# A new table of places for the side steps of two attentions, and a bias added in PSUM

## Chip, cores and metric

The kernel runs on one core of one Trainium2 chip. The metric is the device time of one execution in microseconds, as the median of several runs. A profile of one further execution gives the rows below; its span runs from the first to the last instruction.

## What is computed

Two transformer layers over x of 8 x 512 x 128, each an attention and a mixture of experts with the same expert weights:

```
x = x + attn_a(layernorm(x))   # 16 heads of 8, rotary, causal softmax
x = x + experts(layernorm(x))  # 8 experts of 512 hidden, the best 2 of each token, gated
x = x + attn_b(layernorm(x))   # log map of the input, exp map of q and k, softmax of -(q.k - qt*kt)
x = x + experts(layernorm(x))

# the end of attn_b:
out = out.transpose(0, 2, 1, 3).reshape(b, t, d)
return out @ wo_w.T + wo_b
```

## The kernel before

The program has four stages in a row: attention "a", experts, attention "b", experts. An attention takes the eight sequences (batches) one after the other. A sequence has four tiles of 128 tokens; its 16 heads are worked in four groups of four, two groups to a half.

A batch passes over the scores twice. A score unit (`score_unit`, line 1388) is a product of queries and keys into one of three PSUM banks, and VectorE takes the negated row maxima from it (`maximum`, line 1208); b has 32 of them per half, a has 22, and one more unit turns the maxima round. VectorE splits those into three bf16 parts, and SyncE carries them by DMA into the stacked query rows (`max_rows`, line 473). Then a probability unit (`prob_unit`, line 1406) computes the transposed scores with the maximum already subtracted, into one of two PSUM banks; ScalarE takes the exponential (line 698), 32 per half; and `weighted_sum` (line 1422) multiplies by the values, once for four exponentials. The score units run half a batch ahead of the probability units: in the first half of iteration b stand the scores of the second half of batch b, in the second half those of the first half of batch b + 1.

Between these units stand the side steps, for three other batches at a time:

- for batch b - 1 (`post`, `places`): transpose and divide (oT0 to oT3), transpose again (onormT), project (oproj, line 1460), add to x (line 1075; in b the bias too, line 1079), second layer norm (rstd2, norm2T), copy (rec), router logits, best two experts and their weights (logits, rexp), place in the expert's list (rank); GpSimd then scatters the tokens into the lists (line 609);
- for batch b + 2 (`prep`): transposed normalised input (normT), projections (proj0 to proj3 in a, proj0 and proj1 in b), in a the rotation, in b the exp map (square, root, sinh) and four transposes (hypT0 to hypT3). When these are done GpSimd splits the result into three bf16 parts by four or three instructions (`split`, lines 356 to 362), and SyncE writes the parts to DRAM and reads them back as stacks (`write_parts`, `stack`). In b the first part is a cast by ScalarE (line 769);
- for batch b + 3 (`norm`): statistics, reciprocal root by a power on GpSimd (line 561), in b the log map (rows, rstd, nc, ln; lines 922 to 957), and four instructions that normalise (line 889).

`PLACE` gives each side step a number from 0 to 2: the part in front of the point is the half, the fraction the position in it. `order` sorts for each engine the units and the steps by position; probabilities are spread over 0 to 1 of a half, scores over 0 to 0.86, and VectorE's steps stand 0.03 later than TensorE's, ScalarE's 0.015. The sorted list is the order of that engine's instructions, and every engine works strictly in its own order. On VectorE a step begins at its place; what follows it up to the next named step goes out in pieces, one or two after each score unit (`PIECES`), and what is left by the next step's place goes out there at once:

```python
        lag = 0.0 if eng == "act" and name in ACT_FIRST else LAG[eng]
        items.append((min(p + lag, 1.0), ("side", name)))
```

The orders of SyncE's and GpSimd's queues are written out by hand, one `batch` function each. The middle batches of an attention are two turns of a loop of two batches; batches 0, 5, 6 and 7 stand on their own. Batches 6 and 7 prepare no other batch, and batch 5 prepares one but has no norm for a later one.

## Time and profile before

| | us |
|---|---|
| median of 3 runs | 1667.45 |
| lowest and highest run | 1666.82, 1670.15 |
| the profiled execution | 1668.29 |
| its span | 1666.3 |
| attention a, first to last exponential | 77.9 to 530.0 |
| attention b, first to last exponential | 845.5 to 1446.5 |

The profiled execution is 2.0 us longer than its span. Its rows are compared with its own time; 0.8 us lie between it and the median.

### The profile page before, as it was taken

The page shows a single profiled execution, that of the slowest core. Times are in us where ns is not written, and L with a number is a line of the kernel's source. Part 1 is how long each engine was busy: PE and PEld are TensorE (multiplying, and loading weights), DVE is VectorE, ACT ScalarE, POOL GpSimd, SP SyncE. Part 2 cuts the span into 40 slices and gives each one's busy share as a digit, 9 for nine tenths or more (in the row PEclk, how much of TensorE's full clock was granted, in tenths as well). Part 3 has the DMA queues.
Part 4 walks back from the last instruction along what each step waited for, and adds up shares of the span by engine and source line. Part 5 has one row for each costly group of instructions (what it writes and reads, how often), then busy time and mean ns, then how long its engine had stood idle before and what let it go on. Part 6 is the DMA issues. An engine that isn't in the chain of part 4 may idle for free.

```text
span 1666.3 us, 32299 instructions
## 1 busy us (share of the span) xinstructions
PE 1229.4 (74%) x8800; PEld 699.5 (42%) x8913; DVE 1150.1 (69%) x3236; ACT 781.9 (47%) x1814; POOL 502.9 (30%) x465
## 2 busy tenths in 40 slices
PE   2588888889887199942467778787878788629993
PEld 1244444445443199941122323232323222219993
DVE  5676786787773566634778788878888788256764
ACT  0155555455555044412256666566666566504441
POOL 3210322322222245532423233424341401224551
PEclk9899999999998599965679999889999999959996
DMA  3321202202200278811220202121211210027885
GB/s 120 106 116 61 89 25 74 92 22 73 92 15 15 90 205 243 247 56 59 65 75 23 80 28 87 43 71 33 81 51 51 62 40 15 14 90 213 244 250 157
DMA packets 114820, 148.79 MB, mean 89 GB/s; under 512 B 17256, under 2 KB 84080, under 8 KB 114525
## 3 DMA queue, kind: packets, MB, share of 16 engines
q1 hardware_dynamic: 85256, 82.75, 15.8%
q10 hardware_dynamic: 20736, 47.49, 10.6%
q0 software_dynamic: 8704, 17.06, 2.9%
q8 instruction: 59, 0.97, 0.3%
q14 instruction: 65, 0.52, 0.1%
HBM read 99.69 MB, written 48.07 MB: 89 GB/s over the span
## 4 chain that ended last, share of the span: by engine, by line
PE 50%; DVE 20%; issue 11%; ACT 9%; DMA 4%; SPq 2%; ACTq 1%; POOL 1%; DVEq 0%; another core or an unknown queue 0%; POOLq 0%
PE ps L1583 8%; PE ps L1422 8%; PE ps L1596 8%; PE ps L1406 7%; PE ps L1388 6%; DVE negmax L1208 5%; ACT shared L698 4%; DMA stacks<-maxparts 2%; PE ps L1448 2%; PE ps L1509 2%; PE ps L1391 1%; SPq L473 1%; PE ps L1409 1%; DVE xn L889 1%; ACT oT L706 1%
## 5 line engine op out<-in xcount | busy, mean ns | idle before, releaser
L1208 DVE TENSOR_REDUCE negmax<-ps 128x1 f32<-128x512 f32 (+3 forms) x864 | 551.1, 662 | 208.7 <-PE ps L1391 113.8
L698 ACT ACTIVATE shared<-ps 128x512 f32<-128x512 f32 (+3 forms) x1024 | 500.7, 519 | 407.7 <-PE ps L1409 211.6
L1388 PE MATMUL ps<-stacks 128*128 128x512 bf16 (+3 forms) x969 | 322.6, 360 | 108.2 <-DVE negmax L1208 67.6
L1406 PE MATMUL ps<-stacks 128*128 128x512 bf16 (+3 forms) x967 | 335.6, 359 | 90.2 <-ACT shared L698 61.4
L1422 PE MATMUL ps<-shared,vones 128*16 128x512 f32 (+3 forms) x2048 | 241.7, 545 | 5.1 <-ACT oT L706 1.6
L1388 PEld LDWEIGHTS ps<-stacks 128*128 128x128 bf16 x1024 | 103.0, 101 | 305.0 <-DVE negmax L1208 204.0
L1406 PEld LDWEIGHTS ps<-stacks 128*128 128x128 bf16 x1024 | 101.5, 100 | 263.1 <-ACT shared L698 198.6
L609 POOL DMA_INDIRECT expert_lists<-rec_out,slots x128 | 126.6, 989 | 243.4 <-DVE rec_out L1174 208.4
L669 POOL DMA_INDIRECT expert_rows<-shared,row_ids x144 | 141.1, 980 | 177.0 <-DVE shared L1330 153.5
L1583 PE MATMUL ps<-shared 128*128 128x128 f32 x1152 | 158.0, 282 | 14.3 <-ACT shared L810 14.3
L815 ACT ACTIVATE shared<-ps,shared 128x128 f32<-128x128 f32 x288 | 89.9, 363 | 164.9 <-PE ps L1583 148.1
L1596 PE MATMUL ps<-w,shared 128*128 x1152 | 155.1, 279 | 0.0
L1583 PEld LDWEIGHTS ps<-shared 128*128 128x128 f32 x1152 | 145.0, 198 | 16.0 <-ACT shared L810 16.0
L1596 PEld LDWEIGHTS ps<-w,shared 128*128 128x128 f32 x1152 | 143.2, 195 | 0.1
L1317 DVE TENSOR_SCALAR shared<-ps,shared 128x128 f32<-128x128 f32 x288 | 87.8, 346 | 68.3 <-PE ps L1583 67.2
L561 POOL TENSOR_TENSOR rstd<-var_eps,neghalf 128x4 f32<-128x4 f32 x32 | 32.9, 1032 | 325.3 <-DVE var_eps L886 316.0
L1409 PE MATMUL ps<-cbf 128*128 128x128 bf16 x512 | 109.4, 224 | 6.3 <-DMA stacks<-maxparts 4.5
L1391 PE MATMUL ps<-cbf 128*128 128x128 bf16 x512 | 102.9, 227 | 3.0 <-issue 1.8
L1327 DVE TENSOR_TENSOR shared<-ps,shared 128x128 f32<-128x128 f32 x144 | 42.0, 291 | 49.9 <-PE ps L1596 49.9
L1575 PE MATMUL ps<-const,shared 128*128 128x128 f32 x144 | 40.5, 281 | 42.7 <-DMA shared<-expert_lists 21.7
L810 ACT COPY shared<-ps 128x128 f32<-128x128 f32 x144 | 38.4, 267 | 58.3 <-issue 56.0
L1422 PEld LDWEIGHTS ps<-shared,vones 128*16 128x16 f32 x2048 | 34.3, 95 | 72.3 <-issue 53.3
(190 smaller groups left out, 1479.5 us busy)
## 6 DMA issues: line engine op xcount, KB each, us to landing
shared<-in_wstream ACTq DMA_DIRECT2D x144, 322.0 KB
part_blocks<-parts SPq DMA_DIRECT2D x96, 144.0 KB
stacks<-part_blocks SPq DMA_DIRECT2D x64, 216.0 KB
part_blocks<-parts SPq DMA_DIRECT2D x96, 128.0 KB
stacks<-part_blocks SPq DMA_DIRECT2D x64, 192.0 KB
shared<-expert_lists SPq DMA_DIRECT2D x144, 66.0 KB
ystage<-expert_rows SPq DMA_DIRECT2D x16, 256.0 KB, 5.3
shared<-expert_rows SPq DMA_DIRECT2D x16, 256.0 KB
```

The source lines that it names most:

```text
L609: nc.gpsimd.indirect_dma_start(list_dram[:, :], IndirectOffsetOnAxis(slots[:, k, t:t + 1], 0), rec_out[:, t, k, :], None).then_inc(s["scat ...
L669: nc.gpsimd.indirect_dma_start(y_dram[:, :], IndirectOffsetOnAxis(row_ids[:, k % 4:k % 4 + 1], 0), yrow[:, k % 4, :], None, bounds_check=T ...
L698: nc.scalar.activation(probs[:, quad % 4, h, 0:w], ps[:, SBANKS + i % EBANKS, 0:w], ACT.Exp, scale=SCALE).then_inc(s["exp_done"], 1)
L815: ins = nc.scalar.activation(hidT[:, k % 2, j, :], ps[:, 2 * (k % 2), j * P:(j + 1) * P], ACT.Relu, bias=wbuf[:, k, W_B1 + j:W_B1 + j + 1])
L1208: nc.vector.tensor_reduce(negmax[:, half, :].rearrange("p (g t q) -> p g t q", g=2, q=NT)[:, g, h0:h0 + nh, q], ps[:, i % SBANKS, 0:nh * w ...
L1388: mm = nc.tensor.matmul(ps[:, i % SBANKS, o:o + w], qstacks[odd][:, first_tile(g) + h, q * P:(q + 1) * P], kstacks[odd][:, first_head(g) + ...
L1391: mm = nc.tensor.matmul(ps[:, i % SBANKS, o + w - P:o + w], ident_bf, mask_s, start=False, stop=True)
L1406: mm = nc.tensor.matmul(st[:, 0:S - q0], kstacks[odd][:, first_head(g) + h, kt * P:(kt + 1) * P], qstacks[odd][:, first_tile(g) + h, q0:S] ...
L1409: mm = nc.tensor.matmul(st[:, 0:P], ident_bf, mask_t, start=False, stop=True)
L1422: mm = nc.tensor.matmul(outT[32 * h:32 * h + 16, q0:S], vones[:, kt, first_head(g) + h, :], probs[:, quad % 4, h, 0:S - q0], start=kt == 0 ...
L1583: mm = nc.tensor.matmul(ps[:, 2 * (k % 2) + j // 2, j % 2 * P:(j % 2 + 1) * P], wbuf[:, k, j * P:(j + 1) * P], xgT[:, k % 2, :], start=Tru ...
L1596: mm = nc.tensor.matmul(ps[:, 4 + k % 2, 0:P], hidT[:, k % 2, j, :], w2[:, ds(e * FF + j * P, P)], start=j == 0, stop=j == NF - 1)
```

## The change

Three things change. The table `PLACE` is new for both attentions. SyncE's queue loads the expert rows of a later batch at the head of an iteration instead of behind the stacks (b), and writes the second parts (j = 1) ahead of the row maxima (both); GpSimd's queue takes the power of the first layer norm at the head of an iteration in a. And in b the output bias is no longer added by VectorE: each of the four output projections is followed by a product of a row of ones (1 x 128) with the bias row (1 x 128) into the same PSUM bank.

```diff
-DVE_STEPS = {"a": (0, 42, 2, 8), "b": (8, 43, 2, 22)}
+DVE_STEPS = {"a": (0, 42, 2, 8), "b": (8, 42, 2, 22)}
...
-    "a": {"oT0": 0.20, "oT1": 0.31, "oT2": 0.42, "oT3": 0.53, "onormT": 0.66, "oproj": 0.78, "rstd2": 1.02,
-          "norm2T": 1.20, "rec": 1.22, "logits": 1.34, "rexp": 1.62, "rank": 1.76,
-          "vproj": 0.24, "normT": 0.38, "proj0": 0.60, "proj1": 0.88, "proj2": 1.12, "proj3": 1.28, "rstd": 1.50,
+    "a": {"oT0": 0.20, "oT1": 0.30, "oT2": 0.40, "oT3": 0.51, "onormT": 0.64, "oproj": 0.77, "rstd2": 0.96,
+          "norm2T": 1.09, "rec": 1.11, "logits": 1.40, "rexp": 1.62, "rank": 1.78,
+          "vproj": 0.24, "normT": 0.36, "rstd": 0.34, "proj0": 0.52, "proj1": 0.70, "proj2": 0.90, "proj3": 1.04,
           "vcopy1": 0.16, "vcopy0": 1.16},
-    "b": {"oT0": 0.20, "oT1": 0.31, "oT2": 0.42, "oT3": 0.53, "onormT": 0.66, "oproj": 0.78, "rstd2": 1.02,
-          "norm2T": 1.17, "rec": 1.19, "logits": 1.30, "rexp": 1.56, "rank": 1.70,
-          "vproj": 0.23, "normT": 0.33, "proj0": 0.42, "proj1": 0.52,
-          "square": 0.60, "root": 0.74, "sinh": 0.92, "hypT0": 1.12, "hypT1": 1.24, "hypT2": 1.36, "hypT3": 1.48,
-          "rows": 0.98, "rstd": 1.20, "nc": 1.40, "ln": 1.56,
+    "b": {"oT0": 0.18, "oT1": 0.27, "oT2": 0.36, "oT3": 0.45, "onormT": 0.54, "oproj": 0.63, "rstd2": 0.84,
+          "norm2T": 0.93, "rec": 0.95, "logits": 1.02, "rexp": 1.24, "rank": 1.36,
+          "vproj": 0.23, "normT": 0.31, "proj0": 0.40, "proj1": 0.50,
+          "square": 0.58, "root": 0.70, "sinh": 0.88, "hypT0": 1.08, "hypT1": 1.20, "hypT2": 1.32, "hypT3": 1.44,
+          "rows": 0.94, "rstd": 1.07, "nc": 1.20, "ln": 1.32,
           "vcopy1": 0.16, "vcopy0": 1.16}}
...
+        one_row = sb("one_row", [1, P])
...
-        TABLES = 9
+        TABLES = 10
...
             def batch(ph, b, odd, prev, following):
+                if following >= 3 and ph == "b":
+                    load_rows(b + 3, False)
                 if following >= 1:
                     for half in range(2):
                         stack(ph, b + 1, 1 - odd, half, not prev)
-                if following >= 3 and ph == "b":
-                    load_rows(b + 3, False)
                 max_rows(ph, b, odd, 1)
                 if following >= 2:
-                    write_parts(ph, b + 2, False, (0,))
+                    write_parts(ph, b + 2, False, (0, 1))
                 if following >= 1:
                     max_rows(ph, b + 1, 1 - odd, 0)
                 if following >= 2:
-                    write_parts(ph, b + 2, False, (1, 2))
+                    write_parts(ph, b + 2, False, (2,))
...
+                if following >= 3 and ph == "a":
+                    rstd_of(ph, 0, b + 3, "norm_var", "norm_rstd")
                 if following >= 3 and ph == "b":
                     add_expert_rows(b + 3)
                 if following >= 2 and ph == "b":
                     sinh_series(b + 2)
                 if prev:
                     rstd_of(ph, 1, b - 1, "norm2_var", "norm2_rstd")
-                if following >= 3:
+                if following >= 3 and ph == "b":
                     rstd_of(ph, 0, b + 3, "norm_var", "norm_rstd")
-                    if ph == "b":
-                        log_roots(b + 3)
+                    log_roots(b + 3)
...
+            nc.vector.memset(one_row[:], 1.0).then_inc(first["tables"], 1)
...
-                if ph == "b":
-                    chain.mark(nc.vector.tensor_tensor(xb, xb, bias_o[:].unsqueeze(1).to_broadcast([P, NT, D]), ALU.add))
-                    yield None
-                    chain.settle()
...
                         mm = nc.tensor.matmul(post_bank[:, t * D:(t + 1) * D], onormT[:, t * P:(t + 1) * P],
-                                              (wao if ph == "a" else wbo)[:], start=True, stop=True)
+                                              (wao if ph == "a" else wbo)[:], start=True, stop=ph == "a")
+                        if ph == "b":
+                            mm = nc.tensor.matmul(post_bank[:, t * D:(t + 1) * D], one_row[:], bias_o[0:1, :],
+                                                  start=False, stop=True)
```

## Rows read from the trace of the kernel before

**Rows 1.** The page: busy us of each engine, share of the span, instructions.
```profile
PE 1229.4 (74%) x8800; PEld 699.5 (42%) x8913; DVE 1150.1 (69%) x3236; ACT 781.9 (47%) x1814; POOL 502.9 (30%) x465
```

**Rows 2.** Busy time by stretch: a's batches 1-4, 5, 6; b's 0, 1-5, 6.
```profile
core 0: us, PE busy (x) PEld busy (x) DVE busy (x) ACT busy (x) POOL busy (x), PEclk, DMA share, GB/s
131.90:375.90 244.00, 206.64 (x1814) 113.21 (x1843) 183.47 (x505) 125.46 (x313) 58.17 (x50) 0.94 0.18 62
375.90:433.40 57.50, 49.18 (x455) 27.25 (x461) 43.27 (x115) 31.07 (x79) 15.14 (x14) 1.00 0.20 67
433.40:485.00 51.60, 44.69 (x442) 25.31 (x448) 36.48 (x109) 30.43 (x77) 8.68 (x10) 1.00 0.16 55
845.50:918.90 73.40, 57.21 (x280) 17.66 (x286) 57.38 (x115) 49.74 (x91) 20.20 (x17) 0.91 0.15 47
918.90:1324.60 405.70, 317.70 (x1710) 114.59 (x1740) 331.31 (x841) 256.78 (x472) 136.17 (x122) 0.92 0.18 57
1324.60:1389.80 65.20, 55.92 (x315) 18.52 (x321) 51.88 (x131) 39.86 (x77) 8.19 (x9) 0.97 0.15 49
```

**Rows 3.** The same view, two stretches at the lower clock.
```profile
121.90:125.30 3.40, 3.40 (x16) 1.44 (x18) 2.60 (x5) 2.46 (x5) 0.00 (x0) 0.50 0.00 0
...
1313.10:1320.00 6.90, 5.79 (x17) 0.93 (x18) 6.23 (x23) 1.79 (x3) 0.62 (x2) 0.51 0.00 0
```

**Rows 4.** Timeline of GpSimd, b's batch 3: start us, us, instruction, idle before.
```profile
1143.01 4.06 POOL L358 TENSOR_TENSOR work<-work,parts 72x2048 f32<-72x2048 f32 x1 [6.99 <-DMA part_blocks<-parts]
1147.24 1.89 POOL L360 CAST parts<-work 72x2048 bf16<-72x2048 f32 x1 [0.17 <-POOL work L358]
1149.21 4.06 POOL L362 TENSOR_TENSOR parts<-work,parts 72x2048 bf16<-72x2048 f32 x1
```

**Rows 5.** Timeline of VectorE over the same stretch.
```profile
1145.74 1.38 DVE L1129 TENSOR_TENSOR rt<-rt 128x32 f32<-128x32 f32 x1
...
1147.99 1.16 DVE L1136 TENSOR_TENSOR rk<-rk 128x4 f32<-128x4 f32 x1
...
1149.74 3.55 DVE L1139 TENSOR_TENSOR rk<-rk 128x4 f32<-128x4 f32 x1
...
1153.62 1.11 DVE L889 TENSOR_SCALAR xn<-x,moments,lm 128x128 f32 x4
```

**Rows 6.** Line 1139 alone: least, median and greatest ns of its 16 instructions.
```profile
L1139 DVE TENSOR_TENSOR rk<-rk x16: 150/161/3610, 184.8 to 1468.5; 128x4 f32<-128x4 f32 x16
```

**Rows 7.** Timelines of TensorE and of SyncE, b's batch 3.
```profile
1155.39 0.61 PE L1388 MATMUL ps<-stacks 128*128 128x512 bf16 x1 [4.87 <-DVE negmax L1208]
...
1162.59 1.63 SPq L473 DMA_DIRECT2D stacks<-maxparts  x3
```

**Rows 8.** Timelines of VectorE and TensorE, a's batch 4.
```profile
356.30 2.16 DVE L1100 TENSOR_TENSOR rt<-rt,rk 128x32 f32<-128x32 f32 x1
...
360.27 2.40 DVE L889 TENSOR_SCALAR xn<-x,moments,rstd 128x128 f32 x4
...
363.19 0.34 PE L1388 MATMUL ps<-stacks 128*128 128x384 bf16 x1 [1.87 <-DVE negmax L1208]
```

**Rows 9.** b's prologue: the chain (start us, us, what), and GpSimd's timeline.
```profile
832.26 3.62 DVE lm L957
...
841.74 1.68 DMA stacks<-maxparts
...
831.80 4.05 POOL L362 TENSOR_TENSOR parts<-work,parts 72x2048 bf16<-72x2048 f32 x1
```

**Rows 10.** The chain behind b's last batch.
```profile
1455.00 1.17 PE ps L1460 x8
...
1456.92 0.70 DVE x L1079
```

**Rows 11.** Timelines of GpSimd and VectorE at the head of a's batch 4.
```profile
323.20 0.96 POOL L609 DMA_INDIRECT expert_lists<-rec_out,slots  x1 [0.30 <-issue]
...
325.32 0.69 DVE L1208 TENSOR_REDUCE negmax<-ps 128x1 f32<-128x512 f32 x1
```

## Prediction

> **What bounds the kernel now.** I read the page first. VectorE is busy 69% of the span and TensorE 74% [rows 1], so no engine sets the time alone. What couples them is the banks: TensorE has three PSUM banks for scores and two for probabilities, so a stop on VectorE reaches TensorE after three score units, and through it ScalarE.
>
> Next I read busy time by batch [rows 2]. In the first attention, batches 1 to 4 take 244.0 us, 61.0 each, of which TensorE works 51.7. Batch 5, which has no norm step any more, takes 57.5 with TensorE at 49.2 and at full clock. Batch 6, which has no preparation either, takes 51.6 and leaves TensorE idle for 51.6 - 44.7 = 6.9. In the second attention, batches 1 to 5 take 405.7 us, 81.1 each, with VectorE busy 331.3/5 = 66.3 and TensorE 63.5; batch 6 takes 65.2 and leaves VectorE idle for 13.3. So TensorE leads the first attention and VectorE the second.
>
> Then I read one batch of the second attention in order of time, GpSimd beside VectorE. GpSimd's three split instructions (lines 358, 360, 362) run without pause from 1143.01 to 1153.27 [rows 4]. VectorE meets them with three tiny instructions, two of them 128x4: each lasts until GpSimd's instruction ends, 1.38, 1.16 and 3.55 us [rows 5], where the last of them at its least or median takes 0.15 to 0.16 [rows 6]. TensorE stands 4.87 us for a maximum behind it [rows 7], and ScalarE for TensorE. The excess is 5.6 us a batch, and it comes in six batches (0 to 5), those that prepare another batch. In the first attention a 2.16 us subtraction and the four normalising instructions (2.40 us, against 1.11 unhindered in [rows 5]) meet the same split, and TensorE waits 1.87 us at one of them [rows 8]; the hits there add to about 3.4 us a batch. Behind each of eleven such groups of hits TensorE's granted clock falls to 0.50, that is 1.2 GHz, for some us; the first and the last of the eleven are in [rows 3].
>
> **What the table of places changes.** Sorting the new places gives each engine's order. In the second attention the routing exponential now stands behind VectorE's score unit 8 of the second half (before: 22), the log step behind 12 (22), the rank step behind 14 (27), while hypT3, which releases the split, stays almost where it was, behind unit 16 of TensorE's list (17). The routing and log steps move ahead of the split, and what VectorE does during it is nearly all maxima out of PSUM. In the first attention proj3, which releases the split, goes to 1.04 (1.28), logits to 1.40 (1.34), and the normalising (rstd) from 1.50 to 0.34, so the split again falls among maxima.
>
> First attention: I take for a batch the full-clock work of batch 5 and the idle time of batch 6, 49.2 + 6.9 = 56.1. Batches 1 to 4 go from 244.0 to 224.4 (-19.6), batch 5 from 57.5 to 56.1 (-1.4); batch 0 had part of a hit, -1. Sum -22. The bounds are 0, if VectorE is beside the path there, and -32: five times 3.4 of hits plus the lost clock, (1 - 0.94) x 244 = 14.6.
>
> Second attention: by the hits alone six batches give 6 x 5.6 = 34. By idle time VectorE's work falls to 66.3 - 5.6 - 0.7 (the bias add) = 60.0, plus the 13.3 of batch 6 makes 73.3 against 81.1, five times -7.8, and for batch 0 57.4 - 6.3 + 13.3 = 64.4 against 73.4; together -48. I take the middle, -41. The bounds are 0 and -48.
>
> The rule that speaks against the new order: the straggler. Rank ends some three units behind its place, at about unit 17, and the split starts 2 to 3 us behind hypT3's unit 16, so little more than a unit lies between. [rows 4, 5] show each hit lasting to the end of GpSimd's instruction. The Trainium skill (SBUF — State Buffer, "Who interferes with whom") says that VectorE with two inputs in SBUF and GpSimd contend for one port pair, and that whichever starts first keeps it for its whole instruction. By that rule a single late rank multiplication would cost up to the whole 4.06 in each of six batches, and the sum would be 1625; by the rows' order, with rank done first, it is the one below.
>
> Both prologues have such hits too, the second one on the chain: 3.62 for one tiny multiplication [rows 9]. There SyncE sends all parts of batch 1 ahead of the row maxima, and the split itself ended at 831.80 + 4.05 = 835.85 with the maxima's transfer at 841.74, so the second can give back about 4 at most. I take -2, and as much for the first prologue; bounds 0 and -7.
>
> **The bias.** The four added products per batch have the output projection's shape but for one row of contraction. Nothing here shows one row; the nearest row is the projection itself, 1.17 us for its eight fp32 passes [rows 10]; bounds 0 and 2.3 (twice that, weights changing each time). I take 1.17. The Trainium skill (TensorE: Matmul & The Clock Gate, "Why this matters for your kernels") has a product over 32 rows last as long as one over 128; by it the term would be the same 1.17. VectorE loses the 0.70 us add [rows 10]. Inside batches 0 to 6 both lie beside the other engine's work and I count 0; if only TensorE mattered it would be +8, if only VectorE -5. In the last batch nothing covers them: +1.17 - 0.70 = +0.5. The memset of the row of ones falls in the initial loads and counts 0; uncovered it is one small VectorE instruction, below 0.2.
>
> **Moves priced at nothing, and their cover.** (1) Normalising at 0.34 needs GpSimd's power, which now queues behind the previous batch's scatters. The last of those was issued at 323.20 and took 0.96, and must land; VectorE is at that unit at 325.32 [rows 11]. With a landing like the 1.68 of the maxima [rows 9] and 1 for the power VectorE waits about 1.5 us, with maxima and through them TensorE queued behind it; three score banks cover that. Uncovered: 4 batches x 2 = 8. (2) hypT0 is asked 0.04 earlier, 1.6 us, TensorE's queue behind it; VectorE's hyp step is flushed a unit earlier too. Uncovered 6 x 1.6 = 10. (3) SyncE sends the second parts, four DMAs, ahead of the row maxima. It waits for line 360, over at 1149.13 [rows 4], and the maxima were sent at 1162.59 [rows 7]: 13 us spare, which the earlier split keeps. (4) Two loads of expert rows go ahead of SyncE's stacks; these are needed half a batch later.
>
> **Sum.** Profiled execution 1668.3 (span 1666.3 and 2.0 around it): -22 - 41 - 4 + 0.5 = -66.5, 1601.8. The runs' median lies 0.8 lower: **1601**.
>
> **Rivals.** *Hits move along* (chance 0.12): VectorE carries all its side steps in the first 0.46 of the second half, trails TensorE by three units, and rank or log still meets the split. The 41 are lost: 1642. For it speaks that gap of a unit; against it that VectorE had short waits for scores before the old split. *TensorE alone paces the first attention* (0.12): its 22 are lost, 1623; against it speaks the 1.87 wait for a maximum [rows 8]. *The clock comes back in full* (0.14): without hits no falls; -32, -48 and -7 give 1580. *The hits were only where other waits show* (0.05): the half-batch boundaries, loop returns and table loads take up what is freed, 1667, no change. *The other side* (0.05): the load packed ahead of 1.46 starves TensorE, the clock falls there, and the light stretch from 1.46 to 1.86 runs at 1.2 GHz. That stretch holds a fifth of a batch's 63.5 us of TensorE work, 12.7, and at half speed costs up to as much again; half of that in six batches is 38, and the 41 are not gained: 1680. It decides from 4.3 us a batch, where it has eaten the other gains of 26.
>
> **Chances and range.** The forecast has 0.52, and its own range is 1585 to 1618. The first three rivals are all faster: faster by over 0.2% (what a measurement of this kernel can tell from none) 0.90, the same 0.05, slower 0.05. From 1578, the full return of the clock, to 1645, hits that move along, leaves out little more than the last two rivals.
>
> **What would show it.** Right: lines 1129, 1136, 1139, 950 and 957 at 0.2 us or less in the batches, the split among maxima only, no TensorE wait near 5 us, granted clock near 1 behind the split, batches of 73 to 75 and 56 us. Wrong: a 128x32 multiplication of the rank step (line 1167) of up to 4 us, a VectorE wait for rstd in the first attention, a longer TensorE wait ahead of hypT0, or a new fall of the clock behind 1.46.

## The result, and the profile after

The changed kernel takes 1684.99 us (median of 4 runs, 1683.09 to 1690.61) where the kernel before, run beside it, takes 1668.8 (4 runs, 1666.82 to 1670.78). The ratio is 1.0107 with a 95% interval of 1.0089 to 1.0125: slower by about 1%. The forecast was 1601, in a range of 1578 to 1645, with 0.05 for slower. The meetings of VectorE with GpSimd that the forecast wanted to remove exist; with this table they cost more than before, not less.

The profiled execution takes 1683.09 us, its span is 1681.1, that is 14.8 more than before. First the page's busy times of the changed kernel; the row answers to [rows 1].

```profile
PE 1250.3 (74%) x8976; PEld 710.6 (42%) x8977; DVE 1124.8 (67%) x3229; ACT 782.1 (47%) x1814; POOL 502.9 (30%) x465
```

VectorE has 25 us less to do and TensorE 21 more. Neither says where 14.8 us went. Time by stage does, from the first and last exponentials of each attention in ScalarE's timeline:

| stretch | before | after | difference |
|---|---|---|---|
| up to a's first exponential | 77.9 | 79.7 | +1.8 |
| attention a, first to last exponential | 452.1 | 444.7 | -7.4 |
| between the attentions | 315.5 | 313.1 | -2.4 |
| attention b, first to last exponential | 601.0 | 618.5 | +17.5 |
| behind b's last exponential | 219.9 | 225.1 | +5.2 |

The view of busy time by stretch, with the columns of [rows 2], shows a's batches 1 to 5 one by one, then b's batches 0, 1 to 5 and 6.

```profile
128.70:184.80 56.10, 49.86 (x463) 27.20 (x461) 42.51 (x128) 30.78 (x78) 9.54 (x7) 1.00 0.17 59
184.80:251.40 66.60, 53.07 (x462) 28.94 (x461) 42.24 (x124) 30.94 (x79) 19.60 (x18) 0.93 0.20 64
251.40:307.40 56.00, 50.54 (x463) 27.70 (x462) 43.15 (x133) 30.79 (x78) 12.75 (x12) 0.99 0.18 63
307.40:369.50 62.10, 52.96 (x464) 28.72 (x463) 41.50 (x120) 30.96 (x79) 16.19 (x15) 0.95 0.19 62
369.50:425.30 55.80, 49.93 (x463) 27.21 (x461) 40.35 (x115) 30.89 (x79) 15.56 (x14) 1.00 0.20 70
837.50:906.40 68.90, 56.96 (x284) 17.76 (x285) 52.06 (x115) 49.99 (x92) 20.27 (x17) 0.93 0.16 52
906.40:1328.50 422.10, 323.77 (x1782) 121.38 (x1781) 337.31 (x836) 258.67 (x472) 138.86 (x126) 0.94 0.17 56
1328.50:1395.90 67.40, 58.80 (x329) 19.65 (x328) 50.97 (x130) 40.11 (x76) 8.80 (x9) 1.00 0.11 39
```

In a, batches 1, 3 and 5 take 56.1, 56.0 and 55.8, which is the forecast's 56.1 to within 0.3; batches 2 and 4 take 66.6 and 62.1. In b, batch 0 comes to 68.9 (73.4 in [rows 2]), but batches 1 to 5 take 422.1, 84.4 each, where 81.1 stood before and 73.3 were forecast. So two places went wrong, and each has a view of its own.

**b: the rank step meets the split.** A VectorE instruction that is held until GpSimd's instruction ends is called a hit, as in the prediction. GpSimd's timeline of b's batch 3, which answers to [rows 4]:

```profile
1139.23 4.05 POOL L359 TENSOR_TENSOR work<-work,parts 72x2048 f32<-72x2048 f32 x1 [9.30 <-DMA part_blocks<-parts]
1143.45 1.89 POOL L361 CAST parts<-work 72x2048 bf16<-72x2048 f32 x1 [0.17 <-POOL work L359]
1145.42 4.05 POOL L363 TENSOR_TENSOR parts<-work,parts 72x2048 bf16<-72x2048 f32 x1
```

VectorE over the same stretch, which answers to [rows 5]:

```profile
1136.72 1.11 DVE L892 TENSOR_SCALAR xn<-x,moments,lm 128x128 f32 x4
1137.76 0.18 DVE L1157 TENSOR_TENSOR rt<-ps,counts 128x32 f32<-128x32 f32 x1
...
1139.08 0.68 DVE L1207 TENSOR_REDUCE negmax<-ps 128x1 f32<-128x512 f32 x1
1139.68 3.63 DVE L1172 CAST slots<-rk 128x4 int32<-128x4 f32 x1
1143.22 0.18 DVE L1166 TENSOR_TENSOR rt<-rt 128x32 f32<-128x32 f32 x1
...
1144.14 1.22 DVE L1172 CAST slots<-rk 128x4 int32<-128x4 f32 x1
...
1145.47 4.03 DVE L1176 TENSOR_SCALAR ids<-ids 128x8 f32<-128x8 f32 x1
```

And TensorE, which answers to [rows 7]:

```profile
1136.58 0.60 PE L1528 MATMUL ps<-const,hyp 128*72 128x128 f32 x4
...
1144.28 0.61 PE L1387 MATMUL ps<-stacks 128*128 128x512 bf16 x1 [3.86 <-DVE negmax L1207]
...
1150.37 0.61 PE L1387 MATMUL ps<-stacks 128*128 128x512 bf16 x1 [5.05 <-DVE negmax L1207]
```

The reader adds start and duration. The first cast ends at 1139.68 + 3.63 = 1143.31, GpSimd's subtraction at 1139.23 + 4.05 = 1143.28; the second cast at 1145.36, GpSimd's cast at 1145.34; the last step at 1149.50, GpSimd's second subtraction at 1149.47. Three tiny instructions, each held to the end of the GpSimd instruction that it met. Unhindered the cast takes 0.17, its median in the same view as [rows 6]:

```profile
L1172 DVE CAST slots<-rk x32: 158/170/3640, 181.7 to 1485.2; 128x4 int32<-128x4 f32 x32
```

Taking 0.17 for each of the three, the excess is 8.4 us a batch, where [rows 5] had 5.6. It is 8.4 in batches 1 to 4, 3.3 in batch 5 and nothing in batch 0, 37 in all, so by their own length the hits of the attention are hardly more than the prediction's 34. TensorE stands twice, 3.86 and 5.05, where [rows 7] had 4.87 once. The Trainium skill (SBUF — State Buffer, "Who interferes with whom") lists casts and tensor-scalar operations among those that can take both port pairs and so contend with GpSimd, and reductions as free of it: these rows agree, with 3.63 and 4.03 for the former and 0.68 for a maximum beside the running split.

It shows also why rank is late. hypT3 (line 1528) runs on TensorE at 1136.58, the split starts 2.65 later. VectorE works off the last four normalising instructions (1.11 us) and only then, at 1137.76, begins with rank, 1.47 before the split. It got through half of it.

In b's prologue the tiny multiplication of [rows 9] is gone, and normalising, four instructions of 1.11 together elsewhere, meets the split on the chain instead (start us, us, what). It ends with GpSimd's cast:

```profile
820.25 6.43 DVE xn L892 x4
```

```profile
824.68 1.92 POOL L361 CAST parts<-work 72x2048 bf16<-72x2048 f32 x1 [0.17 <-POOL work L359]
```

**a: normalising waits for scatters that land late.** The hits are gone there: the subtraction of [rows 8], 2.16 in batch 4, now takes 194 ns at most.

```profile
L1099 DVE TENSOR_TENSOR rt<-rt,rk x32: 180/191/194, 171.3 to 1481.1; 128x32 f32<-128x32 f32 x32
```

In their place stands another wait. GpSimd and then VectorE and TensorE at the head of a's batch 2; they answer to [rows 11].

```profile
192.54 0.96 POOL L610 DMA_INDIRECT expert_lists<-rec_out,slots  x1 [0.30 <-issue]
199.03 1.04 POOL L562 TENSOR_TENSOR rstd<-var_eps,neghalf 128x4 f32<-128x4 f32 x1 [5.52 <-DMA expert_lists<-rec_out,slots]
```

```profile
200.10 1.12 DVE L892 TENSOR_SCALAR xn<-x,moments,rstd 128x128 f32 x4 [4.75 <-POOL rstd L562]
```

```profile
203.37 1.11 PE L1447 MATMUL ps<-const,oT 128*128 128x128 f32 x4 [4.70 <-DVE onorm L1072]
```

The last of eight scatters is issued at 192.54, and GpSimd's queue, with the power in it, waits until all eight have landed, which is 6.5 us later. VectorE stands 4.75 us. TensorE stands 4.70, and not for a score bank: its next instruction is the transpose of step oT, whose input VectorE divides behind the wait. Then the granted clock falls to 0.51, the level of 1.2 GHz, as in the stretches of [rows 3]:

```profile
201.50:208.40 6.90, 5.03 (x17) 2.88 (x18) 3.14 (x8) 0.60 (x1) 0.00 (x0) 0.51 0.01 5
```

**Behind the last exponential.** The timeline of TensorE where [rows 10] had one row of 1.17 us for the projection:

```profile
1465.52 0.79 PE L1459 MATMUL ps<-wbo,onormT 128*128 128x128 f32 x2 [0.68 <-ACT onormT L731]
1466.24 0.79 PE L1462 MATMUL ps<-bias_o,one_row 1*128 1x128 f32 x2
...
1470.58 0.79 PE L1462 MATMUL ps<-bias_o,one_row 1*128 1x128 f32 x2
```

Eight such rows fill 5.85 us.

### The profile page after: what moved, and what is told of

Read it like the earlier page. It is cut to its first block, busy times and chain, and to the rows that moved or that the text cites. A ratio compares the mean times of both kernels' runs of the same rounds, so it can differ in the third digit from the quotient of the medians.

```text
span 1681.1 us, 32525 instructions
## 1 busy us (share of the span) xinstructions
PE 1250.3 (74%) x8976; PEld 710.6 (42%) x8977; DVE 1124.8 (67%) x3229; ACT 782.1 (47%) x1814; POOL 502.9 (30%) x465
## 3 DMA queue, kind: packets, MB, share of 16 engines
q8 instruction: 68, 1.11, 0.3%
## 4 chain that ended last, share of the span: by engine, by line
PE 50%; DVE 21%; issue 11%; ACT 8%; DMA 4%; SPq 2%; POOL 2%; ACTq 1%; DVEq 0%; POOLq 0%
PE ps L1585 8%; PE ps L1598 8%; PE ps L1421 7%; DVE negmax L1207 7%; PE ps L1387 6%; PE ps L1405 6%; ACT shared L700 3%; PE ps L1511 2%; PE ps L1447 2%; DMA stacks<-maxparts 2%; DVE slots L1172 1%; PE ps L1459 1%; PE ps L1390 1%; SPq L474 1%; DVE ids L1176 1%
## 5 line engine op out<-in xcount | busy, mean ns | idle before, releaser
L1387 PE MATMUL ps<-stacks 128*128 128x512 bf16 (+3 forms) x1024 | 337.8, 357 | 112.7 <-DVE negmax L1207 71.8
L1405 PE MATMUL ps<-stacks 128*128 128x512 bf16 (+3 forms) x1024 | 347.9, 351 | 70.2 <-ACT shared L700 46.4
L1421 PE MATMUL ps<-shared,vones 128*16 128x512 f32 (+3 forms) x2048 | 235.5, 532 | 4.0 <-ACT shared L700 1.1
L1447 PE MATMUL ps<-const,oT 128*128 128x128 f32 x256 | 43.8, 297 | 34.3 <-DVE onorm L1072 17.8
L359 POOL TENSOR_TENSOR work<-work,parts 128x1024 f32<-128x1024 f32 (+1 forms) x14 | 43.4, 3100 | 76.4 <-ACT work L774 38.7
```

Of the source, the lines that this page charges most:

```text
L1387: mm = nc.tensor.matmul(ps[:, i % SBANKS, o:o + w], qstacks[odd][:, first_tile(g) + h, q * P:(q + 1) * P], kstacks[odd][:, first_head(g) + ...
L1405: mm = nc.tensor.matmul(st[:, 0:S - q0], kstacks[odd][:, first_head(g) + h, kt * P:(kt + 1) * P], qstacks[odd][:, first_tile(g) + h, q0:S] ...
L1421: mm = nc.tensor.matmul(outT[32 * h:32 * h + 16, q0:S], vones[:, kt, first_head(g) + h, :], probs[:, quad % 4, h, 0:S - q0], start=kt == 0 ...
```

## The experiments

Every time is a median, with the ratio to the kernel before on the same chip and its 95% interval. Batch lengths run from the first exponential of a batch to that of the next; a half has 32 exponentials.

**1. Rank behind the split.** The changed kernel with one number of the table for b:

```diff
-          "norm2T": 0.93, "rec": 0.95, "logits": 1.02, "rexp": 1.24, "rank": 1.36,
+          "norm2T": 0.93, "rec": 0.95, "logits": 1.02, "rexp": 1.24, "rank": 1.80,
```

> The changed kernel with one place altered: rank in the second attention at 1.80 instead of 1.36, behind the split. Theory S (stragglers): the excess of the rank step's small instructions at the split, 8.4 us in each of batches 1 to 4 and 3.3 in batch 5 (37 in sum), goes away, nearly all of it reaches the time, and the batches of the second attention come to 77 to 79 us; total near 1650. Rival F (front load): the side steps packed into the first 0.46 of the half set the pace whatever the split does; batches stay at 84 to 87 and the total at 1680 to 1687.

Measured: 1629.26 (1622.59 to 1635.48), ratio 0.9748 [0.9713, 0.9784]. One number is worth 56 us by the medians; by the profiled executions it is 48 (1683.09 to 1635.48). VectorE's timeline of b's batch 3, with the split from 1120.64 to 1130.93:

```profile
1119.16 4.27 DVE L1207 TENSOR_REDUCE negmax<-ps 128x1 f32<-128x512 f32 x7
...
1130.04 0.18 DVE L1157 TENSOR_TENSOR rt<-ps,counts 128x32 f32<-128x32 f32 x1
...
1132.41 0.17 DVE L1172 CAST slots<-rk 128x4 int32<-128x4 f32 x1
...
1133.20 0.17 DVE L1176 TENSOR_SCALAR ids<-ids 128x8 f32<-128x8 f32 x1
```

During the split VectorE takes maxima at 0.61 apiece, and the three instructions of the rank step cost 0.17 each. Only the head of rank still touches the split's end: line 1162 takes 0.65 at 1130.33 where 0.18 is usual. Busy time of b's batches 1 to 5:

```profile
908.80:1282.90 374.10, 313.07 (x1749) 121.50 (x1781) 302.44 (x836) 258.54 (x472) 132.53 (x119) 0.98 0.19 61
```

The batches take 74.8 each instead of 84.4, VectorE is busy 34.9 us less and the clock is back at 0.98. The second half of batch 3, 45.7 in the changed kernel, takes 34.4: 11.3 us for 8.4 of hits. The other 2.9 this run does not divide. The clock can be a part: in the changed kernel's stretch from just behind the first hit on, TensorE does 4.56 us of work at a granted clock of 0.50, which is 2.3 more than at full clock:

```profile
1143.60:1153.90 10.30, 4.56 (x14) 0.80 (x15) 8.43 (x10) 1.19 (x2) 9.13 (x6) 0.50 0.25 76
```

So it is the meeting of rank with the split that sets b's loss, and Theory S holds; the gain was larger than it expected. Part of the surplus is not a hit at all: rank's own work, which experiment 5 shows below, has left the stretch ahead of the maxima.

**2. Normalising later in a.** The changed kernel with the place of a's rstd moved:

```diff
-          "vproj": 0.24, "normT": 0.36, "rstd": 0.34, "proj0": 0.52, ...
+          "vproj": 0.24, "normT": 0.36, "rstd": 0.60, "proj0": 0.52, ...
```

> The changed kernel with one place altered: rstd in the first attention at 0.60 instead of 0.34. Theory W (VectorE waits for GpSimd's power, which waits for the scatters of the batch before to land): the waits at the head of batches 2 and 4 go, with the fall of TensorE's clock behind them; each of these half-batches goes from 36.3 to about 28.5, total 1685 - 16 = 1669, and the first attention, first to last exponential, from 444.7 to 429. Rival P (TensorE paces the first attention, its banks cover the wait): below 4 us gained, 1681 to 1685.

Measured: 1673.03 (1661.17 to 1677.51, 10 runs), ratio 1.0014 [0.9993, 1.0035], 12 us below the changed kernel and 4 above what Theory W expected. Attention a:

```profile
79.80:512.80 433.00, 378.59 (x3452) 204.82 (x3509) 303.62 (x881) 242.66 (x614) 98.69 (x86) 0.99 0.19 66
```

433.0 against 444.7. The first halves of batches 2 and 4 fall from 36.4 and 36.2 to 29.5; b is as slow as before the edit. GpSimd's power comes no earlier, VectorE asks for it later:

```profile
194.02 0.96 POOL L610 DMA_INDIRECT expert_lists<-rec_out,slots  x1 [0.31 <-issue]
200.12 1.04 POOL L562 TENSOR_TENSOR rstd<-var_eps,neghalf 128x4 f32<-128x4 f32 x1 [5.14 <-DMA expert_lists<-rec_out,slots]
```

**3. The bias back on VectorE.** The changed kernel without the four products, with VectorE's add:

```diff
-DVE_STEPS = {"a": (0, 42, 2, 8), "b": (8, 42, 2, 22)}
+DVE_STEPS = {"a": (0, 42, 2, 8), "b": (8, 43, 2, 22)}
...
+                if ph == "b":
+                    chain.mark(nc.vector.tensor_tensor(xb, xb, bias_o[:].unsqueeze(1).to_broadcast([P, NT, D]), ALU.add))
+                    yield None
+                    chain.settle()
...
-                                              (wao if ph == "a" else wbo)[:], start=True, stop=ph == "a")
-                        if ph == "b":
-                            mm = nc.tensor.matmul(post_bank[:, t * D:(t + 1) * D], one_row[:], bias_o[0:1, :],
-                                                  start=False, stop=True)
+                                              (wao if ph == "a" else wbo)[:], start=True, stop=True)
```

> The changed kernel with the output bias of the second attention added by VectorE again, without the product. Theory C (covered inside the batches, costs only in the last): the time behind the last exponential falls from 225.1 to about 222, the rest unchanged; 1681 to 1683. Rival Q (the product sits on TensorE's path in every batch): 1.5 to 3 us back in each of seven batches as well, 1665 to 1673. Rival V (VectorE needed the relief): slower, 1686 to 1690.

Measured: 1680.0 (1676.79 to 1682.74), ratio 1.0071 [1.0043, 1.0099]: 5.0 faster than with the products. Behind the last exponential 221.3 instead of 225.1; the first halves of b's batches 6 and 7 are 1.6 shorter each (36.9 to 35.3, 36.2 to 34.6). The other batches show no saving. That is Theory C, but for batches 6 and 7, where the product is not covered.

**4. Both places together** (the edits of 1 and 2).

> Both altered places, rank at 1.80 in the second attention and rstd at 0.60 in the first. Theories S and W together, which lie in different stages and add up: 1685 - 35 - 16 = 1634, faster than both kernels. Rivals F and P: above 1676.

Measured: 1616.71 (1612.7 to 1623.91), ratio 0.9701 [0.9664, 0.9738]. The gains of experiments 1 and 2, 55.7 and 12.0 by the medians, add up (1684.99 - 67.7 = 1617.3); a's batches 1 to 5 take 58.9 at most, b's 370.8 together. TensorE's timeline gives the products at full clock, in batch 6:

```profile
1282.00 0.38 PE L1459 MATMUL ps<-wbo,onormT 128*128 128x128 f32 x2
1282.32 0.48 PE L1462 MATMUL ps<-bias_o,one_row 1*128 1x128 f32 x2
...
1284.81 0.48 PE L1462 MATMUL ps<-bias_o,one_row 1*128 1x128 f32 x2
1285.23 0.82 PE L1387 MATMUL ps<-stacks 128*128 128x512 bf16 x2
```

From 1282.00 to 1285.23 is 3.23, of which the projection alone has 1.17 in [rows 10]: the products cost 2.1, near the upper bound of 2.3. From the first product to the last, a projection or a product starts every 0.41 or 0.42 ((1284.81 - 1282.32) / 6), whether it contracts over 128 rows or over one.

**5. The split later instead of rank.** The changed kernel with b's hypT3 at 1.52 for 1.44.

> The changed kernel with one place altered: hypT3 in the second attention at 1.52 instead of 1.44, so that the split starts some 3 us later and the rank step, left at 1.36, is done before it. Theory S (the hits alone are the loss): line 1172 is back at 0.17 us in the batches, the batches of the second attention come to 74 to 77, the total to 1629 to 1640, like the run with the late rank step. Rival F2 (the late rank step helped because it takes work out of the crowded first part of the half): the hits go but batches stay at 79 or more, total above 1645.

Measured: 1645.23 (1642.48 to 1649.48), ratio 0.9864 [0.9832, 0.9896]. The hits of rank are gone, but batches 1 to 5 take 386.0, 77.2 each: between the two expectations, with the total at the rival's edge. Both have a part. VectorE and GpSimd in batch 3, with rank at its old place and then the maxima's split, which the later split of GpSimd now meets:

```profile
1120.84 0.18 DVE L1157 TENSOR_TENSOR rt<-ps,counts 128x32 f32<-128x32 f32 x1
...
1124.03 0.17 DVE L1176 TENSOR_SCALAR ids<-ids 128x8 f32<-128x8 f32 x1
...
1134.19 0.28 DVE L1216 TENSOR_TENSOR maxrest<-ps,maxparts 32x128 f32<-32x128 f32 x1
1134.50 1.20 DVE L1218 CAST maxparts<-maxrest 32x128 bf16<-32x128 f32 x1
```

```profile
1131.56 4.07 POOL L363 TENSOR_TENSOR parts<-work,parts 72x2048 bf16<-72x2048 f32 x1
```

The cast of the row maxima, 0.22 in experiment 1, takes 1.20 and ends at 1135.70 with the split (1135.63), on the path to the next half's probabilities. That is 1.0 of the 2.4 by which a batch is longer than in experiment 1 (77.2 - 74.8). The rest fits rank's own work, some 1.6 us from 1120.84 to 1124.20 without the three maxima between: it stands ahead of the half's later maxima here and behind all of them in experiment 1, and TensorE's turn of the maxima (line 1379) starts 30.8 us into the half here, 29.1 there. So of the 9.6 us that experiment 1 gives back in a batch, 7.2 come with rank left at 1.36, and 2.4 belong to the new hit and to the rival's reason.

**6 and 7. What form of the bias is best, once the places are right.** Both have the places of experiment 4. Run 6 has the bias on VectorE (the edit of 3), run 7 one product of 512 columns ahead of the projections:

```diff
+                    if ph == "b":
+                        nc.tensor.matmul(by_tile(post_bank, D), one_row[:],
+                                         bias_o[0:1, :].unsqueeze(1).to_broadcast([1, NT, D]),
+                                         start=True, stop=False)
                     for t in range(NT):
                         mm = nc.tensor.matmul(post_bank[:, t * D:(t + 1) * D], onormT[:, t * P:(t + 1) * P],
-                                              (wao if ph == "a" else wbo)[:], start=True, stop=ph == "a")
-                        if ph == "b":
-                            mm = nc.tensor.matmul(post_bank[:, t * D:(t + 1) * D], one_row[:], bias_o[0:1, :],
-                                                  start=False, stop=True)
+                                              (wao if ph == "a" else wbo)[:], start=ph == "a", stop=ph == "a" or t == NT - 1)
```

> Both altered places (rank 1.80, rstd 0.60) and the output bias added by VectorE again. Theory T (the product costs about 2 us of TensorE wherever TensorE leads: the last three batches and the tail): 5 to 8 us below the 1616.7 with the product, 1609 to 1612. Rival (without the hits VectorE has to spare and the product is covered everywhere but in the tail): 1613 to 1616.

> Both altered places, and the bias laid into the bank first, by one product of the row of ones with the bias row repeated four times (512 columns), the four projections added on top. Theory A (the price of the four small products comes from changing the stationary operand at each of the eight): projection and bias together fall from 3.25 to about 2.1 us and the total to 1611 to 1614. Rival (the price is the passes themselves): projection and bias stay near 3.2, 1615 to 1618.

Measured: 1612.99 (1610.2 to 1614.06), ratio 0.9659 [0.9634, 0.9685], and 1610.08 (1609.48 to 1613.1), ratio 0.9651 [0.9625, 0.9677]. In the first, the gain of VectorE's add over four products is 3.7 by the medians, between the two expectations and next to the rival's, and its ratio's interval overlaps that of experiment 4. The places of a gain are Theory T's, though: the first halves of batches 6 and 7 are 1.6 shorter each than in experiment 4 (36.9 to 35.3, 36.2 to 34.6), and the time behind the last exponential 1.3 (223.3 to 222.0). In the second, TensorE's timeline:

```profile
1281.80 1.12 PE L1459 MATMUL ps<-bias_o,one_row 1*128 1x512 f32 x2
1282.85 1.16 PE L1463 MATMUL ps<-wbo,onormT 128*128 128x128 f32 x8
1283.85 0.38 PE L1387 MATMUL ps<-stacks 128*128 128x512 bf16 x1
```

Bias and projection together take 2.05 from start to start where the alternating form takes 3.23: the number is Theory A's. Its reason is not shown. The profile shows eight weight loads for the eight passes of the four projections in a row too, and these passes fill 1.00 (1283.85 - 1282.85), 0.125 each, where the sixteen of experiment 4 fill 3.23, 0.20 each. Why turns of 128 rows and one row are slower was not tried. VectorE's add and the wide product cannot be told apart by these runs, whose intervals lie on each other.

**8. The product alone**, in the kernel before (the reverse of the edit of 3).

> The kernel before, with its own table and queues, and the bias by the product: this part of the change alone. Theory T: slower by 4 to 8 us, 1673 to 1677, nearly all in batches 6 and 7 and behind the last exponential. Rival V (VectorE is relieved of 0.7 us in each batch where it leads): 1663 to 1668.

Measured: 1675.26 (1672.8 to 1679.87, 12 runs), ratio 1.0036 [1.0022, 1.005]. Behind the last exponential 225.6 (219.9 before); the first halves of batches 6 and 7 are 2.2 and 2.4 longer, the second halves 1.5 and 1.0 shorter, so that the batches are 0.6 and 1.4 longer. The product by itself costs 6.4 by the medians, where experiment 3 gave 5.0 back, and most of it behind the last exponential.

**9. Three places alone**, in the kernel before: b's routing exponential, rank and log step moved behind the split.

```diff
-          "norm2T": 1.17, "rec": 1.19, "logits": 1.30, "rexp": 1.56, "rank": 1.70,
+          "norm2T": 1.17, "rec": 1.19, "logits": 1.30, "rexp": 1.80, "rank": 1.90,
...
-          "rows": 0.98, "rstd": 1.20, "nc": 1.40, "ln": 1.56,
+          "rows": 0.98, "rstd": 1.20, "nc": 1.40, "ln": 1.80,
```

> The kernel before with three places of the second attention altered and nothing else of the change: rexp and ln at 1.80 instead of 1.56, rank at 1.90 instead of 1.70, all behind the split. Theory S (the meeting of the split and VectorE's small instructions is what the second attention loses): the 5.6 us of hits in each of batches 1 to 5 go, with the falls of the clock behind them; batches of 73 to 76 instead of 78 to 83, total 1625 to 1637. Rival R (the packed places of the new table are needed for batches that short): 78 or more, total above 1650.

Measured: 1623.38 (1621.02 to 1628.2), ratio 0.9743 [0.9725, 0.9761]. b's batches 1 to 5:

```profile
907.80:1279.50 371.70, 307.31 (x1710) 114.91 (x1741) 312.52 (x841) 256.89 (x473) 132.15 (x118) 0.96 0.20 62
```

371.7 against 405.7 in [rows 2]; with batch 0 (66.8 against 73.4) the six batches gain 40.6. That is Theory S, and the packed places are not needed for it. In most batches one instruction still meets the split (line 1129, up to 1.81 us).

**10. The queues alone**, in the kernel before: SyncE's loads and second parts and GpSimd's power in the order of the change, the old places.

> The kernel before with the moves in SyncE's and GpSimd's queues alone: expert rows ahead of the stacks, second parts ahead of the row maxima, the power of the first norm at the head of GpSimd's queue in the first attention; places and bias as before. Theory N (these moves are covered): within 4 us of the kernel before, 1665 to 1673. Rival M (they cost or give something of their own, through the row maxima that wait behind the second parts): 1675 or more, or 1660 or less.

Measured: 1667.76 (1664.3 to 1671.17, 11 runs), ratio 0.9993 [0.9982, 1.0004]: no difference, as Theory N has it.

**11 and 12. The parts that gained, put together.** The changed kernel with a's rstd at 0.60 and the whole row of places for b from experiment 9; run 11 with the bias on VectorE, run 12 with the one wide product of 7.

> The second attention's places of the kernel before with rexp and ln at 1.80 and rank at 1.90, its bias added by VectorE, and of the change the first attention's places (rstd at 0.60) and the queue moves. Gains of different stages add up: 46 us of the late steps and the 20 of the first attention (452 to 432 between first and last exponential): 1669 - 66 = 1603, from 1599 to 1608, faster than every kernel so far. Rival (the packed places of the new table are worth something once the hits are gone): 1610 or more.

> The same with the bias by one product of 512 columns instead of VectorE. Theory T (TensorE pays for it in the last batches and the tail, some 1 us of it in each): 2 to 4 us slower than with VectorE, 1604 to 1610. Rival V (VectorE leads and the relief shows): 1 to 4 us faster.

Measured: 1599.91 (1598.53 to 1604.53), ratio 0.9575 [0.9556, 0.9594], and 1601.41 (1598.57 to 1604.17), ratio 0.9587 [0.9568, 0.9607]. These are 4% below the kernel before and 5% below the changed one, and between them there is no difference that the runs can tell, so run 12 decides between neither of its two expectations. In run 11, attention a and b's batches 1 to 5:

```profile
80.00:512.00 432.00, 378.99 (x3452) 205.04 (x3509) 303.80 (x881) 242.42 (x614) 98.49 (x86) 0.99 0.19 66
892.60:1263.40 370.80, 308.29 (x1710) 115.16 (x1741) 311.19 (x841) 256.78 (x473) 132.25 (x118) 0.95 0.19 61
```

## Why the prediction was wrong

The sum had four terms, and a cover that counted 0. By the profiled executions they came out so; run 11 stands beside them, which has other places in b and the bias on VectorE:

| term | forecast | measured | with the places of run 11 |
|---|---|---|---|
| attention a | -22 | -7.4 | -20.1 (432.0 against 452.1) |
| b, batches 0 to 5 | -41 | +11.9 (68.9 + 422.1 against 73.4 + 405.7) | -40.8 (67.5 + 370.8) |
| b, batches 6 and 7 | 0 | +5.6 (the rest of +17.5) | -2.2 |
| prologues | -4 | -0.6 (+1.8 and -2.4) | -0.3 (+2.1 and -2.4) |
| behind b's last exponential (bias) | +0.5 | +5.2 | -0.3 |

**Right: what a batch is worth without hits.** The two forecasts of a clean batch, 56.1 in a and 73.3 in b, were read off batches that have no such steps. a's batches 1, 3 and 5 took 55.8 to 56.1; without hits of rank b's took 73 to 75. Run 11 gives both terms to within 2 us: they were those of a table which keeps these steps out of the split, and the table on trial doesn't. That its whole time, 1599.9, is about the forecast's is in part luck: of the 4 us forecast for the prologues 3.7 did not come, batches 6 and 7 of b gave 2.2 that were not forecast, and a's batch 0 gave 4.0 (54.1 to 50.1) where 1 was. Right too was that a hit lasts to the end of GpSimd's instruction, that the clock falls behind it, and that SyncE's moves (3 and 4) cost nothing (run 10).

**Wrong, and decisive: "by the rows' order, with rank done first".** This step of b's term held that rank at place 1.36 is over before the split that hypT3 at 1.44 releases. It gave rank a length, three score units, and the split a delay, 2 to 3 us behind hypT3. Both were right: with the same place and no split in its way rank takes 3.4 us with three maxima between its pieces (1120.84 to 1124.20 in experiment 5), and the split came 2.65 behind hypT3. What failed is that it set VectorE's unit 17 against TensorE's unit 16 as if both engines stood at the same unit at the same time. When hypT3 ran, TensorE was behind its unit 16 and VectorE behind its unit 14, with 1.11 us of normalising still ahead of rank. So rank began 1.47 before the split and needed 3.4. The places of two engines' lists are not times. The working had both warnings, "little more than a unit lies between" and, in a rival, "trails TensorE by three units", and took the row order all the same. Three runs settle it: the half takes 34.4 for 45.7 us with rank behind the split (experiment 1) and 36.7 with the split behind rank (experiment 5), and run 9 gains 40.6 of the forecast's 41 in the kernel before, by three places alone.

Two of the side remarks missed as well. The rule that was weighed gave "a single late rank multiplication", up to 4.06 and 1625 in all. The hits were three, two casts and a tensor-scalar step, 8.4 together, and no multiplication: that on line 1166 ran at 0.18, in the pause between two of GpSimd's instructions. The rival *hits move along* had the right mechanism for b, at a chance of 0.12, and the wrong price. It left b at its time before, 1642 in all. The hits summed to about as much as before, 37 for 34, but they cost more: TensorE stood 3.86 and 5.05 in a batch, where it had stood 4.87. Putting rank behind the split gives 48.0 back in batches 1 to 5 (422.1 - 374.1), putting the old steps behind it gives 34.0 (405.7 - 371.7). Of the moves priced at nothing, (2) shows its sign, with no price: TensorE's waits for the exp map's result (hyp) sum to 13.4 in batches 0 to 5 of b, where they were 7.7. Whether that reaches the time no run shows; experiment 1 has the same places and batches of 74.8.

**Wrong: move (1), "three score banks cover that".** Normalising at 0.34 was said to wait 1.5 us beside the scatters, covered; uncovered 8. The wait was 4.75 and 4.03 in two batches, and those took 66.6 and 62.1 instead of 56. Two numbers failed. The scatters had landed 6.5 us behind the last issue, where the forecast took 1.68 from another transfer. And the cover was of the wrong queue: TensorE waited 4.70 for a division of the step oT, not for a bank. Experiment 2 gives 11.7 of a's 14.6 us of shortfall back, by the later place alone. Batch 3 shows the condition. There the scatters begin 5.7 us ahead of the batch's first exponential, not 1.3, as a loop return lies between, and the power, though the last scatter (issued at 254.59) takes about as long to land, is done 10.9 us into the batch instead of 15.3:

```profile
261.28 1.04 POOL L562 TENSOR_TENSOR rstd<-var_eps,neghalf 128x4 f32<-128x4 f32 x1 [5.73 <-DMA expert_lists<-rec_out,slots]
```

VectorE reaches the step about 10.5 into a batch (batch 2: 200.10 - 4.75 - 184.80), so it waits 4.75 in the one and next to nothing in the other.

**Wrong in size: the bias.** The term was 1.17 for the products less 0.70 for the add, and nothing inside batches. At full clock the products cost 2.1 (experiment 4), near the bound. The Trainium skill (TensorE: Matmul & The Clock Gate, "Why this matters for your kernels") has a product over 32 rows last as long as one over 128; for one row the trace agrees in so far as products and projections alike start 0.41 to 0.42 apart. But four products did not cost what the projection costs: in turns with it, eight such rows fill 3.23, where its four parts in a row take 1.17. In the tail, behind the last exponential, projections and products run at 1.2 GHz, 5.85 us, where before the projections alone took 1.17 at full clock. There the clock has a part of its own: it falls 5.1 us behind the last exponential, at 1461.1, where before it fell 13.4 behind, at 1459.9; with the bias on VectorE the tail is still 1.4 longer than before (221.3 against 219.9), so 3.8 of the 5.2 go with the products. And "beside the other engine's work" does not hold for batches 6 and 7, which prepare no other batch: without the products they are 1.6 shorter each (experiment 3), 3.2 of their 5.6. The other 2.4 stay with the new places, as run 11, with the old ones, has these batches 2.2 shorter than the kernel before.

**Not gained: the prologues.** In the first, the four normalising instructions that took 3.69 us on the chain before are off it, but GpSimd's split starts 2.0 later (67.53 for 65.51, 1.0 of it already there at the first score product of the chain), and SyncE writes its parts before it sends the row maxima. These were ready at 74.56 and left at 75.91, where before they left at 74.12, as soon as they were ready. The working had this order of SyncE's for the second prologue and not for the first. The second's -2.4 cannot be told from scatter: its stretch, which holds the experts too, took between 308.3 and 317.0 in the other runs here.

**Open.** Why a scatter takes 6.5 us to land was not tried. In b the median is 2.3, and in a SyncE's transfers of stacks, the last issued from 190.21 on, run beside it; that is an argument and no more. How much of a hit's cost beyond its own length is the clock's was not separated by a run.

## What to carry to other kernels

A place in an engine's list is not a time: before a step is put ahead of an event that another engine releases, find in a trace where its own engine stands when the other releases the event, and compare the step's whole length, and all that stands ahead of it there, with the gap. Where the gap is shorter, put the step behind the event. For a step that now waits on a transfer, find the landing in the trace of that very transfer, and follow the waiting engine's next users down to the named instruction, since a cover by banks does not help a side step that reads the result at once. And when a change of many numbers loses, run each group alone: here one number of the table outweighed all the rest, and two numbers and the old form of the bias turned a loss of 1.1% into a gain of 3.4% (experiment 6).

## What the runs showed of the hardware that was not expected

- A 128x4 cast from fp32 to int32 and a 128x8 tensor-scalar step, 0.17 us alone, were held for 3.63 and 4.03 us, each by one GpSimd subtraction, to within 0.03 us of its end, while a 128x512 maximum out of PSUM beside it took its usual 0.7.
- A half with 8.4 us of such hits was 11.3 us longer than one with the same steps behind the split, and 9.0 longer than one with the split behind the steps, which kept 1.0 of hits. From the end of the first hit the granted clock was 0.50 for 10.3 us.
- Small fp32 products of two passes, over 128 rows and over one row in turns, started every 0.41 to 0.42 us, where four over 128 rows in a row filled 1.00, 0.25 each; one product over one row and 512 columns took 1.05 (1282.85 - 1281.80) where four of 128 columns, in turns with the projections, cost 2.1.
- Eight scatters had all landed 6.5 us behind the issue of the last at the head of a's batch 2; in b the median from issue to landing is 2.3, by the view of DMA issues of b's attention:

```profile
expert_lists<-rec_out,slots POOLq DMA_INDIRECT x56, 2.3
```
